# Convolution: GpSimd adds two tiles of a quad in one operation of 1024 columns

## What was changed

GpSimd's two adds of a quad, tiles 1 and 2, become one operation on two neighbouring tiles of `total` and both tiles of `bent`. It waits until both are bent, counts two at its end, and each of the two waits that names one of the tiles now names the count after the pair. In GpSimd's list the order of a step was add, low, add, add, low, add; it is pair, low, pair, low.

```diff
-    POOL_AT = {(0, 1): 1, (0, 2): 2, (1, 2): 3, (1, 1): 4}
+    POOL_AT = {(0, 1): 2, (0, 2): 2, (1, 2): 4, (1, 1): 4}
...
-            def add(v, g, j):
+            def add_pair(v, g):
                 if v % TO == 0:
                     return
-                row = total[:, v // TO % 2, g * BANKS + j, :]
-                pool.wait_ge(bent_done, NT * v + BENT_AT[g, j])
+                first = g * BANKS + BY_POOL[0]
+                rows = total[:, v // TO % 2, first:first + 2, :]
+                pool.wait_ge(bent_done, NT * v + max(BENT_AT[g, j] for j in BY_POOL))
                 if v % TO > 1:
-                    pool.wait_ge(pool_added, adds_until(v - 1) - 4 + POOL_AT[g, j])
-                pool.tensor_tensor(row, row, bent[:, g, j - 1, :], ALU.add).then_inc(pool_added, 1)
+                    pool.wait_ge(pool_added, adds_until(v - 1) - 4 + POOL_AT[g, BY_POOL[0]])
+                pool.tensor_tensor(rows, rows, bent[:, g, :, :], ALU.add).then_inc(pool_added, 2)
...
             for v in range(STEPS):
-                add(v, 0, 1)
+                add_pair(v, 0)
                 if v + 2 < STEPS:
                     low(v + 2, v % 2, 0)
-                add(v, 0, 2)
-                add(v, 1, 2)
+                add_pair(v, 1)
                 if v + 2 < STEPS:
                     low(v + 2, v % 2, 1)
-                add(v, 1, 1)
```

## What the kernel has to compute

```python
top_feat = local_feat[jnp.arange(b)[:, None, None], jnp.arange(t)[None, None, :], top_A]
x = jnp.swapaxes(top_feat.reshape(b * n, t, c), 1, 2)
y = lax.conv_general_dilated(x, conv_w, window_strides=(1,), padding='VALID', dimension_numbers=('NCH', 'OIH', 'NCH'), feature_group_count=c)
y = jnp.swapaxes(y + conv_b[None, :, None], 1, 2)
mu = jnp.mean(y, axis=-1, keepdims=True)
var = jnp.mean(jnp.square(y - mu), axis=-1, keepdims=True)
ln = (y - mu) * lax.rsqrt(var + LN_EPS) * ln_gamma + ln_beta
act = jnp.where(ln >= 0, ln, NEG_SLOPE * ln)
out = jnp.mean(act, axis=1)
```

## Where the time went without the edit

| what | value |
|---|---|
| kernel, median of 3 runs | 5117.13 us |
| profiled execution, its own time | 5113.18 us |
| span of the profiled execution | 5111.1 us |
| TensorE busy | 4759.1 us, 93% |
| VectorE busy | 4378.2 us, 86% |
| ScalarE busy | 3613.4 us, 71% |
| GpSimd busy | 2396.3 us, 47% |
| GpSimd waiting for a bend ahead of an add | 168.7 us, 200 times |

### One profiled run, no edit

The page is one execution under the profiler, slowest core; times in us unless marked ns, Lnnn a source line. Parts: engine busy times, 40 slices in busy tenths (PEclk is TensorE's granted clock), DMA queues, the critical chain, the costliest instruction groups (busy, mean ns, idle before and its releaser), DMA issues. The chain is left out here.

```text
span 5111.1 us, 74776 instructions
## 1 busy us (share of the span) xinstructions
PE 4759.1 (93%) x23400; PEld 3559.3 (70%) x23400; DVE 4378.2 (86%) x7661; ACT 3613.4 (71%) x7804; POOL 2396.3 (47%) x1637
## 2 busy tenths in 40 slices
PE   7999899999999999699999699999999999999997
PEld 6888788888888888476767466556555655555654
DVE  4334399999999999599999799999999999999998
ACT  3333388888888888333434398888888988898987
POOL 1000000000000000334433288998989898989897
PEclk9999999999999999799999799999999999999999
DMA  5665543343333433334434344444444435354534
GB/s 189 214 214 190 169 98 88 96 98 85 98 97 86 100 95 88 118 111 142 133 127 130 104 132 148 133 150 149 150 147 148 152 130 167 130 167 133 165 133 136
DMA packets 471081, 682.56 MB, mean 134 GB/s; under 512 B 99873, under 2 KB 230945, under 8 KB 470690
## 3 DMA queue, kind: packets, MB, share of 16 engines
q1 hardware_dynamic: 470690, 677.79, 43.0%
HBM read 476.33 MB, written 201.33 MB: 133 GB/s over the span
## 5 line engine op out<-in xcount | busy, mean ns | idle before, releaser
L1807 PE MATMUL p_bank<-p_g_h,p_win 128*128 128x512 f32 (+1 forms) x3328 | 1418.1, 426 | 114.3 <-DVE p_total L1722 83.7
L1807 PE MATMUL p_bank<-p_g_l,p_win 128*128 128x512 f32 (+1 forms) x3328 | 1316.8, 396 | 0.0
L1537 POOL TENSOR_TENSOR p_total<-p_total,p_bent 128x512 f32<-128x512 f32 x800 | 1132.4, 1426 | 168.7 <-ACT p_bent L1610 168.7
L1807 PEld LDWEIGHTS p_bank<-p_g_h,p_win 128*128 128x128 f32 (+1 forms) x3328 | 630.9, 190 | 472.2 <-issue 277.9
L1527 POOL TENSOR_TENSOR p_g_l<-p_full,p_g_h 128x512 fp32r<-128x512 f32 (+1 forms) x416 | 713.8, 1716 | 79.4 <-ACT p_g_h L1571 72.8
L613 DVE TENSOR_REDUCE p_nmax<-p_score 128x1 f32<-128x1024 f32 x512 | 624.8, 1220 | 122.0 <-PE p_score L492 122.0
L430 POOL TENSOR_TENSOR p_res<-p_folded,p_rinv 128x256 f32<-128x256 f32 x128 | 78.7, 615 | 1387.5 <-DVE p_rinv L633 1386.6
L580 ACT ACTIVATE p_e_h<-p_turned 128x512 fp32r<-128x512 f32 x1024 | 556.7, 597 | 232.5 <-PE p_turned L504 232.2
L1807 PEld LDWEIGHTS p_bank<-p_g_l,p_win 128*128 128x128 f32 (+1 forms) x3328 | 633.6, 190 | 102.3
L620 DVE TENSOR_TENSOR p_e_l<-p_turned,p_e_h 128x512 fp32r<-128x512 f32 x1024 | 655.7, 682 | 11.1 <-ACT p_e_h L580 2.1
L570 ACT ACTIVATE p_expd<-p_score,p_nmax 128x1024 f32<-128x1024 f32 x512 | 574.4, 1122 | 10.9 <-DVE p_nmax L613 10.9
(11 more groups left out here) (190 smaller groups left out, 8135.7 us busy)
## 6 DMA issues: line engine op xcount, KB each, us to landing
p_win<-chosen SPq DMA_DIRECT2D x416, 256.0 KB, 2.8
p_win<-chosen SPq DMA_DIRECT2D x416, 192.0 KB, 3.1
p_f_win<-feat_rows SPq DMA_DIRECT2D x208, 256.0 KB, 3.7
p_f_win<-feat_rows SPq DMA_DIRECT2D x208, 192.0 KB, 4.1
p_x_tok<-in_x SPq DMA_DIRECT2D x16, 2048.0 KB, 9.4
qk_hi<-p_qk_out SPq DMA_DIRECT2D x64, 512.0 KB, 2.7
qk_lo<-p_qk_out SPq DMA_DIRECT2D x64, 512.0 KB, 3.6
v_split<-p_v_out SPq DMA_DIRECT2D x64, 512.0 KB, 3.2
```

The costliest lines, as they stand in the source:

```text
L1537: pool.tensor_tensor(row, row, bent[:, g, j - 1, :], ALU.add).then_inc(pool_added, 1)
L1807: ins = pe.matmul(bank[:, g, j, :], win[rows, v % 2, c, t * P:(t + 1) * P], gg[rows, v % 2, c, :], start=c == 0 and part == 0, stop=c == 1 ...
```

## On the chip

Slower: a run takes 12.2% more time than it did.

The changed kernel takes 5742.46 us (median of four runs, 5741.69 to 5742.88) against 5116.72 us before: 1.122 times the time (95% interval 1.121 to 1.124), 626 us more.

What follows compares the result with a forecast made beforehand. It took a loop through GpSimd's late second low half and TensorE as the bound: 11.1 to 11.9 us a step against 10.5. A likeliest 0.9 us in some 192 steps gives 173 us: 5290 us, range 5215 to 5350.

Steps and rivals of the forecast that it cites:

- the path on which it was forecast: In the convolution: GpSimd's adds, then the second low half, then TensorE's next step; 0.6 to 1.3 us lost a step.
- That GpSimd's columns, not its operations, cost time: GpSimd's adds: time goes with columns, so one 1024-column add costs what two 512-column ones do; nothing of the adding saved.
- the forecast's 1.43 and 1.5 us for a narrow add: GpSimd's 512-column operation: 1426 ns in the mean; two adds 2.99 us beside VectorE's work.
- That the second low half comes late and TensorE waits for it: GpSimd's second low half ends at 3508.8 to 3509.6 instead of 3507.1, after TensorE wants it at 3508.41.
- a loop over GpSimd's list: Low half, TensorE's first tile and turn, second bend, GpSimd's 8.7 to 9.5 us: 11.1 to 11.9 us a step.
- two narrow adds cost "2.99 us beside VectorE's work", "perhaps 2.6 where VectorE leaves it alone": GpSimd's adding in the convolution: one 1024-column add should cost what two 512-column adds do, 2.6 to 2.99 us.
- TensorE's pace of 10.5 us a step: Convolution, 200 of 208 steps: TensorE sets the pace, in order, at about 10.5 us a step before the change.
- That the kernel is not slower if the wide add takes at most 2.35 us: GpSimd's second low half still ends by 3508.3, time stays 5117 us; chances: faster 0.01, within 0.2% 0.05.

## Review

### Why the prediction was right in its direction and wrong in its size

The forecast was 5290 us, within 5215 to 5350, and slower with a chance of 0.94; measured were 5742 us. The direction came out right, but the path on which it was forecast is not the one that set the time.

**The main cause.** In 198 of the 208 steps VectorE's fill of 96 rows, an operation with two inputs in SBUF that makes features of a later step, has to wait until GpSimd's 1024-column add is over. It took 2.61 us in the mean instead of 0.78. The delay goes on to the statistics, to ScalarE's root, to VectorE's adds and to TensorE, which idles 2.2 us ahead of its transpose where it idled 0.4: a step of 12.33 us instead of 10.5. After such idling TensorE's granted clock fell to its lower level (1.2 GHz) for a part of many steps: one of them had 0.74 in the mean and took 14.25 us. With the second input taken away from the fill, the same add beside it, the fill took 0.72 us and the kernel 5408 us. With the wide adds kept but each moved behind a low half, so that the fill of 96 rows met none (0.72 us in the mean), the kernel took 5103 us, no more than the kernel before.

**That GpSimd's columns, not its operations, cost time: right.** A wide add took 2.34 us at least, two narrow ones 2 x 1.26. The adding in all was 1038 us against 1132. But the forecast's 1.43 and 1.5 us for a narrow add were not its own time: they held waits for VectorE.

**That the second low half comes late and TensorE waits for it: a real effect, but not the one that bound.** The forecast had a loop over GpSimd's list of 11.1 to 11.9 us a step, ending in the second low half, with which TensorE opens its next step. With two narrow adds in the pair's place, the same order and the same wait for both bends, the step was 11.20 us, 8.87 of them GpSimd's from the first add to the second low half, TensorE opened it on the low half, and the kernel took 5259 us, some 145 us over the kernel before. In the changed kernel itself the low half was there 1.5 us before TensorE opened its step, as TensorE was held up elsewhere.

**The step that failed: two narrow adds cost "2.99 us beside VectorE's work", "perhaps 2.6 where VectorE leaves it alone".** The forecast took the two durations as a small loss of GpSimd's and gave VectorE none, so VectorE kept its old times in the sum. The trace of the kernel before could have said that the two exclude each other: the fill's 0.83 us was 0.28 us beside a narrow add, in which it got nowhere, and 0.55 us after it. An exclusion by whole instructions makes the other engine wait up to the whole length of one, and the change doubled that length just ahead of a VectorE operation on the path. At the full clock this was worth some 245 us (5504 us with the wide adds and TensorE kept busy by matmuls for nothing, 5259 with narrow adds in the same places).

The Trainium skill, "SBUF — State Buffer", section "Who interferes with whom", has the rule: VectorE with two SBUF inputs and a GpSimd instruction that reads SBUF contend, the first to issue holds the shared pair for its whole instruction, and the other fully blocks. The trace agrees: in the step shown the fill began 0.26 us after the add did, and ended 0.54 us after the add's end. By the same section the form of `tensor_scalar` that also writes its accumulator is not among those that take the pair; here it took 0.72 us beside a wide add.

**What the forecast had no term for: the clock.** It set TensorE's pace of 10.5 us a step as it was. The mean granted clock was 0.86 in most of the convolution, 1.00 before. With 8 matmuls a step done for nothing in the idle stretch the clock stayed at 1.00 and the kernel took 5504 us, so the clock's share was 238 us.

**That the kernel is not slower if the wide add takes at most 2.35 us: not met, and not what decided.** The two wide adds of the step shown took 2.40 and 2.80 us, 2.60 in the mean of all. With the same 2.61 us in the mean, but behind the low halves, the kernel lost nothing. What the add did to VectorE made the loss.

### What to carry to other kernels

When an operation takes two different times in one trace, look at what the other engine does beside it: here each longer time was the own time plus a wait for the end of the other's instruction. Where two engines exclude each other by whole instructions, making one of them twice as wide saves the other nothing and doubles its longest wait, so ask first which operation on the path will start behind it. A wide operation can be free once it is moved to where the other engine reads PSUM, as here. And an idle stretch of TensorE in every step can cost more than its own length, where the clock falls after it.

### What the runs showed of the hardware that had not been expected

- VectorE's fill waited for GpSimd's wide add with two SBUF inputs (up to 2.87 us) and did not with one, in a form that also writes a sum: 0.71 to 0.72 us in all 206 cases.
- An add with one input in PSUM ran at 0.63 us beside a wide add of GpSimd.
- Idle stretches of TensorE of 2.1 us in the mean ahead of the transpose of each step went with a granted clock of 0.86 in the mean; ones of 1.0 us at the same place (narrow adds in the pair's place) with 1.00.
- Doing more work on TensorE, 8 matmuls a step for nothing, made the changed kernel 238 us faster.
